# Bf16 transposes and a three-piece bf16 look-up in the weighted pass of a graph kernel

## The diff under test

The one-hots that are summed with stay f32. A second pair of one-hots (`turn_hot`) is written in bf16, turned in bf16, and taken out of PSUM as bf16. The inverse counts are split into three bf16 pieces, side by side, so that a look-up is one bf16 matmul of 18 columns per chunk where it was an f32 matmul of 6; `weigh` multiplies all 18 by the type's one-hot and its reduction adds the pieces up.

```diff
+        turn_hot = pre_at[:, 0:4 * 2 * P].rearrange("p (n k f) -> p n k f", n=4, k=2)
+        c6 = take(2 * 3 * TYPES).rearrange("p (k q) -> p k q", k=2)
...
-                    act.activation(ot_sb[:, n % 4, :], tr_ps[n % 2][:, 0:2 * P], ACT.Copy).then_inc(p.turned_out, 1)
+                    act.activation(ot_bf[:, n % 4, :], tr_ps[n % 2].bitcast(BF16)[:, 0:2 * P], ACT.Copy)\
+                        .then_inc(p.turned_out, 1)
...
+                    if p.weighted:
+                        for k in range(2):
+                            last = dve.tensor_scalar(turn_hot[:, n % 4, k, :], iota128[:, :],
+                                                     dloc[:, bass.ds(i * BODY + (2 * n + k), 1)], None, ALU.is_equal)
...
-                    dve.tensor_tensor(c6, sum_ps[n % 2].rearrange("p (k f) -> p k f", k=2)[:, :, D:ACCW],
-                                      types1h[:, bass.ds(i * BODY + 2 * n, 2), :], ALU.mult).then_inc(p.c6, 1)
+                    dve.tensor_tensor(c6.rearrange("p k (q t) -> p k q t", q=3),
+                                      sum_ps[n % 2].rearrange("p (k f) -> p k f", k=2)[:, :, D:D + 3 * TYPES]
+                                      .rearrange("p k (q t) -> p k q t", q=3),
+                                      types1h[:, bass.ds(i * BODY + 2 * n, 2), :].unsqueeze(2)
+                                      .to_broadcast([P, 2, 3, TYPES]), ALU.mult).then_inc(p.c6, 1)
...
+            for q in range(3):
+                link(dve.tensor_copy(icnt_pieces[:, :, q, :], icnt[:, :, :]))
+                if q < 2:
+                    link(dve.tensor_tensor(icnt[:, :, :], icnt[:, :, :], icnt_pieces[:, :, q, :], ALU.subtract))
+            link(dve.tensor_copy(ident16[:, :], ident[:, :]))
...
-                        last = pe.transpose(tr_ps[n % 2][:, k * P:(k + 1) * P], onehot[:, n % 4, k, :], ident[:, :])
+                        last = pe.transpose(tr_ps[n % 2].bitcast(BF16)[:, k * P:(k + 1) * P], turn_hot[:, n % 4, k, :],
+                                            ident16[:, :])
...
-                        last = pe.matmul(sum_ps[n % 2][:, k * 256 + D:k * 256 + ACCW],
-                                         ot_sb[:, n % 4, k * P:(k + 1) * P],
-                                         icnt[:, bass.ds(blks[2 * n + k], 1), :].rearrange("p a t -> p (a t)"),
-                                         start=True, stop=True)
+                        last = pe.matmul(sum_ps[n % 2][:, k * 256 + D:k * 256 + D + 3 * TYPES],
+                                         ot_bf[:, n % 4, k * P:(k + 1) * P],
+                                         icnt_pieces[:, bass.ds(blks[2 * n + k], 1), :, :]
+                                         .rearrange("p a q t -> p (a q t)"), start=True, stop=True)
```

More of the change, by code:

```diff
@@ L71 @@
 ACCW = D + TYPES
-ARENA = 39100
+ARENA = 39124
 GROUPS = -(-NB // 4)
@@ L163, in gnn_kernel @@
         icnt = sb("inv_type_count", [P, NB, TYPES])
+        icnt_pieces = sb("inv_type_count_pieces", [P, NB, 3, TYPES], BF16)
+        ident16 = sb("ident_bf16", [P, P], BF16)
         srow = sb("sort_index_ring", [P, SORT_BODY], I32)
@@ L286, in gnn_kernel @@
         rows_in = table[:, 0:WIDE * D].rearrange("p (c f) -> p c f", f=D)
-        c6 = take(2 * TYPES).rearrange("p (k t) -> p k t", k=2)
+        turn_hot = pre_at[:, 0:4 * 2 * P].rearrange("p (n k f) -> p n k f", n=4, k=2)
+        c6 = take(2 * 3 * TYPES).rearrange("p (k q) -> p k q", k=2)
         def flat(node):
```

## The computation

```python
seg = dst * t + edge_type
msgs = x[src]
sums = segment_sum(msgs, seg, n * t).reshape(n, t, d)
cnt = segment_sum(ones, seg, n * t).reshape(n, t, 1)
mean = sums / maximum(cnt, 1.0)
h = einsum('ntd,tdo->no', mean, W_l) + x @ W_r.sum(0) + (b.sum(0) + emb.sum(0))
y = layernorm(h) * gamma + beta
return relu(y)
```

## The kernel as it stood

| | |
|---|---|
| median of 3 runs | 4851.66 us (4847.74 to 4851.94) |
| profiled execution | 4862.66 us, span 4860.8 us |
| TensorE clock, mean | 0.757 of full |
| PE / weight loads / DVE / ACT / POOL busy | 75 / 59 / 53 / 29 / 56% |
| third pass, look-ups from first to last start | 3749.8 to 4434.5 us |
| window 3750 to 4430 us: PE, DVE, ACT, POOL busy | 568.2, 291.0, 224.2, 393.3 us of 680; clock 0.50 |

### Its profile

One profiled execution on the slowest core, in us unless ns is written; L12 is line 12 of the kernel. 1 busy time (PEld: TensorE's weight loads), 2 busy tenths in 40 slices (PEclk: granted clock), 3 DMA queues, 4 the chain that ended last, 5 costly groups with the idle time before them and its releaser, 6 DMA issues.

```text
span 4860.8 us, 90365 instructions
## 1 busy us (share of the span) xinstructions
PE 3621.3 (75%) x20284; PEld 2876.1 (59%) x20285; DVE 2552.3 (53%) x8257; ACT 1385.7 (29%) x3324; POOL 2742.3 (56%) x2814
## 2 busy tenths in 40 slices
PE   6986665888883786777767677776789888885777
PEld 4765554777763774555546545554666666664775
DVE  6333335656511376777764577777442444446355
ACT  2321120000011404333327533333563333333411
POOL 0157777777766702777757377676541655562720
PEclk9999895555556998888879988888896555555997
DMA  9234333222324983777786477778652111113983
GB/s 291 70 104 132 130 125 81 52 53 53 50 9 146 386 237 93 183 182 187 183 141 194 125 179 181 183 185 164 167 137 90 43 40 40 40 43 44 400 270 93
DMA packets 666453, 669.50 MB, mean 138 GB/s; under 512 B 117649, under 2 KB 542970, under 8 KB 666249
## 3 DMA queue, kind: packets, MB, share of 16 engines
q0 software_dynamic: 134688, 357.94, 27.8%
q1 hardware_dynamic: 531690, 310.62, 24.0%
HBM read 434.62 MB, written 233.72 MB: 137 GB/s over the span
## 4 chain that ended last, share of the span: by engine, by line
PE 30%; issue 19%; POOL 18%; DVE 14%; DMA 11%; DVEq 5%; ACT 3%; POOLq 0%; ACTq 0%; SPq 0%
POOL records L752 7%; POOL arena L758 5%; PE psum L1865 4%; PE psum L2005 4%; DMA arena<-table_uw,gather_index_ring 4%; PE psum L1881 3%; DVE arena L1310 3%; PE psum L1862 3%; POOL arena L824 2%; DMA arena<-backward_messages,run_of_lane 2%; DMA source_rows<-arena,run_written_by_lane 2%; DVEq L1313 2%; POOL source_rows L817 2%; PE psum L1874 2%; POOL arena L807 1%
## 5 line engine op out<-in xcount | busy, mean ns | idle before, releaser
L758 POOL DMA_INDIRECT arena<-table_uw,gather_index_ring x864 | 873.1, 1011 | 630.7 <-DVE gather_index_ring L1305 330.3
L1310 DVE TENSOR_TENSOR arena<-arena,psum 128x128 f32 (+1 forms) x1980 | 568.5, 287 | 474.5 <-PE psum L1865 163.6
L758 POOL DMA_INDIRECT arena<-table_y,gather_index_ring x432 | 408.4, 945 | 410.9 <-PE psum L1899 188.9
L758 POOL DMA_INDIRECT arena<-x_in_rows,gather_index_ring x432 | 426.2, 987 | 140.7 <-issue 115.5
L752 POOL DMA_INDIRECT records<-arena,sort_index_ring x392 | 381.9, 974 | 196.9 <-issue 118.6
L1928 PE MATMUL psum<-arena 128*128 128x128 f32 x1728 | 339.7, 324 | 192.4 <-ACT arena L1008 183.9
L1918 PE MATMUL psum<-arena 128*128 x2592 | 460.8, 320 | 0.0
L1928 PEld LDWEIGHTS psum<-arena 128*128 128x128 f32 x1728 | 252.1, 210 | 286.7 <-DVE arena L1310 244.7
L1000 ACT ACTIVATE arena<-psum 128x256 bf16<-128x256 f32 x434 | 166.4, 383 | 815.1 <-PE psum L1910 807.9
L1910 PE MATMUL psum<-ident,arena 128*128 128x128 f32 x868 | 220.6, 343 | 217.8 <-issue 109.0
L1918 PEld LDWEIGHTS psum<-arena 128*128 128x128 bf16 x2592 | 289.0, 111 | 108.7 <-issue 0.2
(11 more groups left out here) (296 smaller groups left out, 6941.6 us busy)
## 6 DMA issues: line engine op xcount, KB each, us to landing
arena<-src_local_by_group SPq DMA_DIRECT2D x252, 256.0 KB
backward_messages<-arena SPq DMA_DIRECT2D x108, 516.0 KB
arena<-source_rows SPq DMA_DIRECT2D x108, 512.0 KB
arena<-records SPq DMA_DIRECT2D x108, 512.0 KB, 4.3
source_rows<-arena SPq DMA_DIRECT2D x1, 27648.0 KB
arena<-table_uw,gather_index_ring POOLq DMA_INDIRECT x864
arena<-ea_in_rows SPq DMA_DIRECT2D x98, 128.0 KB
table_y<-arena SPq DMA_DIRECT2D x25, 384.0 KB
```

The lines of the kernel that those rows point to most:

```text
L758: pool.indirect_dma_start(out=gat_sb[:, n, k, 0:wide], out_offset=None, in_=rows, in_offset=bass.IndirectOffsetOnAxis(ap=gring[:, 2 * n + ...
L1310: dve.tensor_tensor(slot, slot, ps, ALU.add).then_inc(p_added, 1)
```

## A guess before measuring

The prediction took a ring between TensorE and VectorE to bound the third pass, 3.08 us a pair. Its terms, -0.62 + 0.48 + 0.05 = -0.09 us over 216 pairs, gave about -20 us: 4831 us, range 4795 to 4868.

## Measured

The kernel now needs 1.2% less time.

The changed kernel takes 4791.33 us, median of four runs (4788.2 to 4794.35); the kernel before takes 4851.8. The ratio is 0.9879, 95% interval 0.9867 to 0.9891: faster by 60.5 us.

The account below looks back on a forecast made before the run.

Parts of the forecast that it names:

- the ring: Third pass: TensorE looks up, VectorE makes weights, one-hots and the add, which frees the next look-up; 3.08 us a pair.
- 0.48 us a pair: Third pass, VectorE: cost of two more one-hots per pair, behind the weights and ahead of the add, at the existing pace.
- Estimated at 0.40 us: Third pass, TensorE: the look-up of a pair falls from 1.02 us to 0.40, a saving of 0.62.
- the 0.05 allowed: Third pass, VectorE: the three-fold product and its reduction add perhaps 0.05 us a pair.
- -0.62 + 0.48 + 0.05 = -0.09 us a pair: Third pass: look-up saving, two more one-hots, and larger product with reduction; over 216 pairs about -20 us.
- The shorter transposes: Third pass, TensorE: the transposes shrink but ran beside the adds, so they are worth almost nothing.
- Writing bf16: Third pass, VectorE: bf16 output should not slow a one-hot; a 512-wide bf16 cast took 427 ns, an f32 comparison 507.
- The clock: Third pass, TensorE: should stay low, about half; if it rose, VectorE would still set the pace.
- VectorE is the branch that ends last: Third pass: VectorE would set the pace even at a higher clock, returning most of TensorE's relief on the ring.
- GpSimd's gathers: Third pass: two per pair at 0.94 us with 0.30 between, about 2.5 us, a floor further down.
- relieved of more than a microsecond a pair: Third pass: TensorE loses more than a microsecond of work a pair, most of it returned by VectorE on the ring.
- The rival of the busiest engine: Third pass: TensorE's busy time, 84% of the pass, sets the pace, so shorter transposes give the gain; no chance stated.

## Looking back

### Why the prediction was right in direction and wrong in size

**The main cause.** The third pass became faster because the f32 look-up of a pair, 1.02 us on TensorE, became a bf16 one of 0.32 us. The whole change gained 60.5 us, where about 20 were forecast. With that look-up put in alone, the kernel took 4746.89 us, 92.5 us less than the kernel before beside it. Against it stand two more one-hots per pair on VectorE: with those added alone to the kernel before, it took 4892.88 us, 53.5 us more. The two don't simply add up, which would leave 39.0 us: behind the short look-up VectorE has more to spare (one-hots at 3998.10 and the add at 3998.67, so 0.57 us where 0.39 are needed, 0.18 in place of 0.13), and the two one-hots, with the bf16 transposes, lengthen the pass by 31.9 us there, against 52.4 for the one-hots behind the long look-up. What the round's ends share in that was not tried.

**The step that failed: what the add waited for before the change.** The third pass goes from look-up to look-up in steps, one for each pair of chunks. The prediction drew the ring as look-up, weights, one-hots, add, and charged the two new one-hots in full, 0.48 us a pair. Before the change the add waited for something else: the sums on TensorE, which follow the look-up. In the trace each add started 0.15 us behind the end of the sums (4015.31 and 4015.46; 4027.61 and 4027.76), while VectorE could have begun it about 0.13 us earlier. So VectorE had slack that absorbed part of the new work. It is not the same in every step: where VectorE also copies gather indices it had next to none (one-hots at 4021.20, add at 4021.61). One unread one-hot added to the kernel before lengthened a step by 0.06 us (3.08 to 3.14) and a second by another 0.20 (3.34). The two together cost 0.26 us in such a step and not 0.48; over all 216 pairs of the pass, 53.5 us make 0.25 a pair.

**The size of a one-hot.** The 0.48 us was the length from the first start to the last end of two one-hots. Instructions on VectorE overlap there: in the changed kernel the next one began 0.39 us after the first of the two (4006.97 and 4007.36), so a queued one takes 0.195 us. Lengths of records in this queue don't add up; starts do. The Trainium skill, "VectorE: DVE Perf Modes", section "The DRAIN you can't avoid", says that a next operation that is not held starts before the pipeline of the one before has emptied; this trace agrees, with starts 0.195 us apart and records of 0.286 us.

**The look-up.** Estimated at 0.40 us, measured at 0.32: a saving of 0.70 in place of 0.62. The weights grew by 0.02 us (from product to one-hots, 0.42 us before, 4014.52 to 4014.94, and 0.44 after, 4003.76 to 4004.20), less than the 0.05 allowed.

**The sum with these terms.** The prediction's was -0.62 + 0.48 + 0.05 = -0.09 us a pair. Along VectorE's branch, which ends last after the change, it is -0.70 + 0.26 + 0.02 = -0.42 us a step: of the 0.33 between them, 0.13 is the slack, 0.09 the length of the queued one-hots, 0.08 the look-up and 0.03 the weights. Measured, the steps went from 3.08 to 2.72 us in the example (two steps in 4008.61 - 4003.18 = 5.43) and to 2.70 on average over the pass, -0.38. The rest lies in steps where the one-hots took 0.52 to 0.66 us in place of 0.48 (why they did was not tried), and in the step in which VectorE copies gather indices, which went from 3.08 to 2.79. Of eight steps in a round the three around its end save only 0.46 us together (from the last look-up of a round to the third of the next, 10.14 us before and 9.68 after), where the program has VectorE read block numbers and the overlap of pairs starts again; how much either costs was not tried. Five steps of 0.38 and 0.46 make 2.36 us a round, and 27 rounds about 64 us. The prediction's -0.09 us over all 216 pairs made 20.

**What held.** The pass is a ring through both engines and the add, not a sum of busy times. The shorter transposes were called worth almost nothing, and are: with bf16 one-hots and bf16 transposes alone and the f32 look-up kept, the kernel took 4888.44 us, 49.1 more than before, and its pass was only 4.9 us shorter than with the same one-hots unread and f32 transposes. But they were close to counting: with two unread one-hots added, the f32 transposes end 0.03 us ahead of the next look-up. Writing bf16 cost VectorE nothing extra (286 ns each, as the f32 one-hots of the kernel before). The clock stayed at 0.50. After the change VectorE is the branch that ends last, 0.46 us behind the sums at 4004.63, as the prediction said. GpSimd's gathers were no limit then: between 3750 and 4350 us they waited 115.2 us for the sums to free their buffers. TensorE was said to be relieved of more than a microsecond a pair; its busy time in the pass fell from 572.5 to 388.5 us, 0.85 a pair.

**The rival of the busiest engine.** TensorE was busy 568 of 680 us, which invites one to count any microsecond taken off it. The Trainium skill, "Perfetto Trace Analysis", section "Identifying the Most-Contended Engine", says to optimize the engine of highest occupancy first, and to judge TensorE's headroom by MFU (its useful arithmetic as a share of its peak) and by the busy share of its weight loads. By the weight loads, 445.8 of 680 us, TensorE ranks first here too (GpSimd 393.3). This case agrees by half: relief of TensorE inside the ring (look-up, 0.70 us a pair) gave 92.5 us; relief beside it (transposes, 0.30 us a pair: 0.69 to 0.39), tried where VectorE's one-hots set the pace, gave about 5.

### What to carry to other kernels

Where two branches meet at one instruction, find for several repetitions which branch ended just ahead of its start, and note how much the other had to spare; new work on the other branch was free up to that slack here, and at full price beyond. Count queued instructions by the distance of their starts, not by the length of their records. When a change has a part that shortens the ring and a part that loads it, time the parts alone: here the cheaper look-up works from the turned f32 one-hots as well, and without the bf16 one-hots and transposes its pass is 32 us shorter than with the whole change.

### What was not expected of the hardware

A bf16 weight load of 128x128 took 105 ns at the low clock (0.50), where the look-up's f32 load had a median of 333 ns, and two bf16 look-ups together 0.32 us; a mean of 108 ns had been read at a granted clock of 0.99, in a different part of the kernel. The transposes at the low clock shrank far less, from a median of 422 to one of 311 ns each.
